# Two Silu stages of a selective-scan kernel put at one chunk with one instruction each, one logarithm and one transpose stage put at other chunks

## What was changed

The Silu of the convolution of item i and the Silu of the gate of item i-2 stand at the same chunk (20 modulo 64; the gate's stood at 16). Each is one instruction over 128x2048 where it was four over 128x512, and each is signalled once. The logarithm of the mean square stands at the chunk of the logarithms of the softplus (36 modulo 64; it stood at 49), and its exponential two chunks behind. Two of the four transposes of y, their multiplication with the gate and the first output projection stand one to four chunks later.

```diff
-        SILU_GATE = 80
-        RMS_LOG = -79
-        RMS = -77
+        RMS_LOG = LOGS - CHUNKS
+        RMS = RMS_LOG + 2
-        TURN = [82, 88, 97, 98]
-        TURN_OUT = [83, 90, 98, 99]
-        MO = [(83, 83), (92, 93), (98, 99), (100, 102)]
-        MO_OUT = [87, 94, 102, 105]
+        TURN = [85, 89, 97, 98]
+        TURN_OUT = [86, 90, 98, 99]
+        MO = [(87, 87), (92, 93), (98, 99), (100, 102)]
+        MO_OUT = [88, 94, 102, 105]
...
             def silu_conv(i):
-                for f in range(KI):
-                    act.wait_ge(conv_step, (i * KI + f + 1) * TAPS)
-                    act.activation(xm[:, f, :], xm[:, f, :], ACT.Silu).then_inc(xm_ready, 1)
+                act.wait_ge(conv_step, (i + 1) * KI * TAPS)
+                act.activation(xm[:, :, :], xm[:, :, :], ACT.Silu).then_inc(xm_ready, 1)
 
             def silu_gate(i):
                 act.wait_ge(bg_by_act, taken("gate", i, KI - 1))
-                for f in range(KI):
-                    act.activation(gate[:, f, :], gate[:, f, :], ACT.Silu).then_inc(gate_ready, 1)
+                act.activation(gate[:, :, :], gate[:, :, :], ACT.Silu).then_inc(gate_ready, 1)
...
-                for i, j in turns_of(c, [SILU_GATE]):
+                for i, j in turns_of(c, [SILU_CONV + 2 * CHUNKS]):
                     silu_gate(i)
...
                 for k in part(piece, XD, KI):
-                    pe.wait_ge(xm_ready, i * KI + k + 1)
+                    pe.wait_ge(xm_ready, i + 1)
...
                 if j == 0:
-                    dve.wait_ge(gate_ready, KI * (i + 1))
+                    dve.wait_ge(gate_ready, i + 1)
```

## The computation

```python
xz = rmsnorm(x) @ in_w.T + in_b
xm, res = jnp.split(xz, 2, axis=-1)
xm = silu(causal_conv4(xm) + conv_b)                  # "Silu of the convolution"
x_dbl = xm @ xp_w.T                                   # -> dt (64), B (16), C (16)
delta = softplus(x_dbl[..., :64] @ dt_w.T + dt_b)
h = h * exp(delta * A) + (delta * xm) * B             # a scan over time, per state
y = (h * C).sum(-1) + xm * D_ssm
y = y * silu(res)                                     # "Silu of the gate"
out = y @ out_w.T + out_b
```

## Where the time went without the edit

| | before |
|---|---|
| median of 3 runs | 3246.86 us |
| span of the profiled execution | 3242.6 us |
| ScalarE busy (60.6 %) | 1964.5 us |
| GpSimd busy (57 %) | 1840.7 us |
| VectorE busy (69 %) | 2224.5 us |
| TensorE busy (85 %) | 2770.4 us |
| busy in 902 to 1019 us: TensorE, VectorE, ScalarE, GpSimd | 101.46, 105.73, 104.00, 99.22 us of 117 |
| decays (L1011) in 900 to 1300 us | 219 |

### One profiled run, no edit

One profiled execution on the slowest core, in us unless ns is written; L12 is line 12 of the kernel. 1 busy time (PEld: TensorE's weight loads), 2 busy tenths in 40 slices (PEclk: granted clock), 3 DMA queues, 4 the chain that ended last, 5 costly groups with the idle time before them and its releaser, 6 DMA issues.

```text
span 3242.6 us, 46830 instructions
## 1 busy us (share of the span) xinstructions
PE 2770.4 (85%) x15574; PEld 2050.8 (63%) x15575; DVE 2224.5 (69%) x3185; ACT 1964.5 (61%) x3280; POOL 1840.7 (57%) x1920
## 2 busy tenths in 40 slices
PE   3878888888888888898897897989898699999985
PEld 1566666666666666666676675657557566666664
DVE  2798899888899888889889983444443533333337
ACT  4888889988888897898997872322322011211114
POOL 2799788889789888889878883011010122222225
PEclk9899999999999999999999998999997699999998
DMA  3011111111111111111111111011011112322114
GB/s 91 27 36 43 34 43 46 44 46 47 53 35 48 40 40 40 40 40 43 40 54 52 43 53 62 1 52 53 1 40 61 49 65 98 114 82 83 49 47 156
DMA packets 119744, 169.58 MB, mean 52 GB/s; under 512 B 13795, under 2 KB 78563, under 8 KB 119555
## 3 DMA queue, kind: packets, MB, share of 16 engines
q1 hardware_dynamic: 96562, 124.63, 12.5%
q10 hardware_dynamic: 16128, 23.78, 2.1%
q0 software_dynamic: 6864, 18.75, 1.8%
HBM read 131.20 MB, written 26.48 MB: 49 GB/s over the span
## 4 chain that ended last, share of the span: by engine, by line
PE 47%; POOL 21%; DVE 13%; issue 10%; ACT 7%; DMA 1%; SPq 1%; DVEq 0%; ACTq 0%; POOLq 0%
POOL arena L802 14%; PE psD L1186 13%; PE psD L1527 7%; DVE arena L1738 6%; PE psD L1304 5%; PE psA L1321 3%; POOL arena L786 3%; PE psA L1186 2%; POOL arena L774 2%; PE psD L1398 2%; ACT arena L1011 2%; PE psA L1518 2%; PE psD L1419 2%; PE psD L1261 1%; PE psD L1244 1%
## 5 line engine op out<-in xcount | busy, mean ns | idle before, releaser
L802 POOL TENSOR_TENSOR arena<-arena 128x512 f32<-128x512 f32 x1024 | 1128.0, 1123 | 10.5 <-POOL carry L798 0.2
L1304 PE MATMUL psD<-ident,arena 128*128 128x128 f32 x4096 | 650.6, 282 | 228.9 <-DVE arena L1738 207.4
L1304 PEld LDWEIGHTS psD<-ident,arena 128*128 128x128 f32 x4096 | 466.2, 143 | 549.1 <-DVE arena L1738 277.6
L1011 ACT ACTIVATE arena<-arena,negA 128x512 f32<-128x512 f32 x1024 | 712.9, 712 | 2.5 <-DVE arena L1738 1.8
L1738 DVE TENSOR_TENSOR_SCAN arena<-arena,carry,psD 128x512 f32<-128x512 f32 x512 | 634.9, 1268 | 50.8 <-PE psA L1321 45.9
L1738 DVE TENSOR_TENSOR_SCAN arena<-arena,psD 128x512 f32<-128x512 f32 x512 | 605.2, 1208 | 75.1 <-PE psA L1321 64.0
L1321 PE MATMUL psA<-ident,arena 128*128 128x128 f32 x4096 | 624.1, 275 | 13.6 <-POOL arena L802 13.4
L1001 ACT ACTIVATE arena<-arena,bc 128x512 f32<-128x512 f32 x640 | 456.4, 713 | 125.7 <-PE psD L1304 125.3
L1321 PEld LDWEIGHTS psA<-ident,arena 128*128 128x128 f32 x4096 | 482.7, 143 | 26.9 <-POOL arena L802 26.5
L1186 PE MATMUL psD<-arena 128*128 128x512 f32 (+4 forms) x1128 | 415.2, 509 | 52.2 <-POOL strip L748 31.9
L786 POOL TENSOR_SCALAR arena<-arena,bc 128x512 f32<-128x512 f32 x384 | 280.0, 729 | 263.0 <-PE psD L1304 259.4
(11 more groups left out here) (239 smaller groups left out, 3755.0 us busy)
## 6 DMA issues: line engine op xcount, KB each, us to landing
arena<-c_dram SPq DMA_DIRECT2D x256, 256.0 KB, 3.3
arena<-in_W ACTq DMA_DIRECT2D x16, 1024.0 KB, 6.3
write_w_sb<-write_w_sb SPq DMA_DIRECT2D x72, 128.0 KB, 2.0
arena<-in_x SPq DMA_DIRECT2D x8, 1024.0 KB, 7.3
arena<-ys_dram SPq DMA_DIRECT2D x16, 512.0 KB, 4.9
arena<-x_dram SPq DMA_DIRECT2D x7, 1024.0 KB, 5.3
x_dram<-arena SPq DMA_DIRECT2D x8, 512.0 KB, 3.1
o_dram<-arena SPq DMA_DIRECT2D x32, 128.0 KB, 1.7
```

Source lines behind the costliest of these rows:

```text
L802: pool.tensor_tensor(h_ring[:, c % H_SLOTS, :], h_ring[:, c % H_SLOTS, :], c_rows[:, v % C_SLOTS, :], ALU.mult).then_inc(c_weighed, 1)
L1011: act.activation(da_ring[:, c % DA_SLOTS, :], dt[:, i % 2, f, :], ACT.Exp, scale=negA[:, f, n:n + 1]).then_inc(da_ready, 1)
L1304: mm = pe.transpose(psD[:, c % FILL_BANKS, j * P:(j + 1) * P], g[:, (c // KI) % 2, j, c % KI * P:(c % KI + 1) * P], ident[:, :])
```

## Timing with the edit

The changed kernel took 3305.1 us (median of 4 runs, 3303.64 to 3308.27) beside 3246.05 us for the kernel before (4 runs, 3225.53 to 3249.0): ratio 1.02, 95 % interval 1.0158 to 1.0243. It is 59 us slower. One of the four executions before, at 3225.53 us, was 20 us quicker than the other three, and two of the seven beside the last two experiments (3221.98 and 3223.31 us) lay as low, which widens the intervals.

A forecast was written before the change was run, and what follows sets the result against it. No engine alone bounds the scan: four, busy 85 to 90 %, wait for one another through short rings. Gains of 1.5 and 2 us less 1.2 were netted as about 2.2 us an item, 35 us in all: 3212 us, range 3172 to 3252.

The forecast's parts named there:

- loads and instructions are saved on ScalarE: ScalarE: four loads an item, 5.1 us, plus 0.6 us from single Silus; 5.7 us an item, some 90 us over 16.
- the logarithm's load lay on the path: Logarithm of the mean square on ScalarE: its load stands on the chain of waits; about 1.5 us of its pair counted.
- the gate's Silu with its loads stopped the others for about 2 us: Gate's Silu on ScalarE: its lump with loads stopped the other engines for perhaps 2 us, which the change removes.
- the longer wait for the convolution's Silu costs TensorE 1.2 us an item: Projection behind the convolution: begins 1.9 us after the Silu begins, not 0.74, so TensorE gives back about 1.2 us an item.
- the load, Silus and load at the convolution grow from 4.75 to about 6.4 us: ScalarE at the convolution: the lump of work there grows from 4.75 to about 6.4 us.
- The later transposes of y crowd the same chunks on TensorE, but stay off the end: Moved y stage on TensorE: crowds the same chunks but stays off the end, the last two keeping their places; no size.
- The rival that the forecast named: At each convolution the scan starves 3 us more, removed lumps were covered; about 15 us slower, near 3262 us; slower: 0.15.

The follow-up runs named there:

- the last two experiments: Changed kernel with the first transpose of y one chunk earlier (84 for 85), 3298.02 us; kernel before with only the convolution's Silu as one instruction, 3275.07 us.

## Afterwards

### Why the prediction was wrong

The forecast was 3212 us, 35 us faster; the kernel took 3305.1 us against 3246.05 us, 59 us slower.

The main cause: the change took work off ScalarE and paid with longer waits on TensorE's chain into the scan, at one place of each item (one of the 16 passes over half a sequence, of 64 chunks each, one scan a chunk). Two of its parts did that. Moving two of the four transposes of y, the first one's product with the gate and the first output projection (the y stage) one to four chunks later, alone, made the kernel 44 us slower (3293.45 against 3249.26 us). Making the convolution's Silu one instruction cost 25 us alone (3275.07 against 3250.06 us), and 36 us within the change (3305.1 against 3269.2 us with that Silu in four again). What is left, the gate's Silu joined to the convolution's, its one instruction and the logarithm's place, gave about 24 us (3293.45 with only the y stage moved, 3269.2 with these added).

The sum 44 - 24 + 36 = 56 us is 3305.1 less 3249.26 us by its making and proves nothing further. The shares also depend on the order in which the parts are put in. With both Silus as one instruction and the logarithm moved, but the gate's Silu and the y stage at their old places, the kernel took 3277.84 us, 29 us slower, and moving those two added 27.

- That loads and instructions are saved on ScalarE (forecast 90 us over the scan): right in kind; ScalarE's busy time fell by 73.2 us. Of 64 loads, four an item, 56 went (142 to 86), which is 71.8 us; the single Silus, forecast at 0.6 us an item, left only the other 1.4 us. A load takes 1283 ns in both kernels, and one Silu over 2048 columns 1.9 us, as worked out. The Trainium skill (ScalarE: Activation LUTs, What ACT_TABLE_LOAD costs) gives 1283 ns for the load, which the trace agrees with, and about 1380 ns more for a drain at every switch. The trace shows no such time here, and the measurement decides: in the kernel before a decay ended at 946.94 us, the load began at 946.95 and the Silu at 948.25, with the instruction's 1.28 us between.
- That the logarithm's load lay on the path, worth 1.5 us an item, because it stood on the chain of waits: not so. Chunks 36 to 63 of an item, which hold its old place and its new one, took 51.52 us before and 51.38 after, 0.14 us an item. A link of a chain followed back from some instant is not yet time that is saved when it goes.
- That the gate's Silu with its loads stopped the others for about 2 us: about right in size. Joining it to the convolution's Silu, with its one instruction and the logarithm's place, gave 24 us, 1.5 us an item. The 1.4 us that chunks 18 and 19 of an item became shorter are not all its own: 0.7 of them came with the y stage moved alone.
- That the longer wait for the convolution's Silu costs TensorE 1.2 us an item: under-sized. It counted the length of the Silu from its start, 1.9 us instead of 0.74, but not that the start itself moves: three of the four had been allowed to run ahead of VectorE's last step of the convolution, and the single one waits for it, 0.5 us an item when this was the only edit (8.3 us in all) and 1.8 us within the change (28.2 us in all). TensorE's wait went from 6.9 to 29.5 us, and alone the single instruction made chunk 22 1.6 us longer, 25 us over the kernel; with the y stage behind it, 2.5 us.
- That the load, Silus and load at the convolution grow from 4.75 to about 6.4 us: under-sized, and in none of the terms of the sum. In the stretch read from the changed kernel they ran from 985.65 to 993.80 us, 8.15 us, as the wait of 1.86 us for VectorE stands among them. The terms that were counted, 1.5 and 2 less 1.2 us, make 2.3 and not 2.2 us an item.
- "The later transposes of y crowd the same chunks on TensorE, but stay off the end": this is the step that failed. It put the moved y stage at nothing, and alone that cost 44 us, 2.8 us an item. It looked at the end and not at the places where the stage stands in every item. The old tables gave the first output projection four chunks until VectorE read it, and had the first transpose ahead of the projection of the convolved tile; the new ones put the transpose behind the first half of that projection and the output projection behind all of it, with one chunk until each is read. VectorE runs in order, so its wait is a wait of the next scan. The wait for the transposes went from 16.0 to 56.9 us with this move alone, and to 74.6 us with the whole change; the wait for the output projections from 25.3 to 56.9 us.

The Trainium skill (PSUM — Partial Sum Buffer, Engine vs sequencer instructions) has the queues of ScalarE, VectorE and GpSimd as strict first in, first out, and TensorE's matmuls as running in program order. The traces agree: in the changed kernel VectorE sat 5.32 us ahead of its reader of y, which started at 996.58 us, and the next scan started only behind it, at 997.19 us.

The rival that the forecast named, a scan starved by 3 us at each convolution with the removed lumps covered by the lead, had the right place, but its price does not follow from its own term: 3 us an item over 16 items are 48 us, near 3295 us, and not 15 us and 3262. The single Silu alone measured 1.6 us an item; the rest of the 59 us came with the y stage, which the rival left out too.

What stays open: how the 44 us of the y stage split. Reading the output projection one chunk later gave back 10 us, putting the first transpose ahead of the projection 7 us; in the first the wait moved to the next scan, in the second partly to the gate's Silu (28.9 us). Both together, or a wider spread of the tables, were not tried. Nor was the gate's Silu joined with the y stage left where it was: the old table read the first product with the gate at chunk 19, ahead of the joined Silu at 20, so some move of it comes with the joining.

### What to carry to other kernels

When several instructions are merged into one, look at both ends: it starts when the last of its inputs is there, and its first reader gets it when all of it is done. If producer and reader were pipelined tile by tile, the merge can cost about the whole overlap, here 1.6 us an item, for a Silu 0.3 us shorter (1.91 us against 2.19).

In a schedule where every engine is in order, the chunks between a writer and its reader can be worth more than busy time, as here, where 73 us of ScalarE were saved and 59 us lost. Before a stage is moved, ask of each engine what stands directly ahead of the writer in its order, and what stands directly behind the reader. And a table of the mean length of each place in the loop, before and after, shows in one look where a change acts; here it cleared 56 of 64 chunks at once.

### What the runs showed of the hardware that was not expected

TensorE's granted clock fell around chunks 20 to 28 in 13 of 15 items after the change, for 1.3 to 3.4 us and once for 9.0 us, and in none before. The windows below show the longest, in the kernel after. Each line has the stretch; busy us and instructions of TensorE, its weight loads, VectorE, ScalarE and GpSimd; granted clock; DMA. TensorE is busy for 0.54 us of 2 in 982 to 984 us, and the clock is at half, its 1.2 GHz level, from 986 to 994 us at least:

```profile
979.00:982.00 3.00, 2.92 (x20) 1.98 (x19) 3.00 (x4) 1.54 (x3) 1.87 (x2) 1.00 0.25 87
982.00:984.00 2.00, 0.54 (x5) 0.30 (x3) 1.93 (x5) 1.86 (x3) 1.79 (x3) 1.00 0.00 0
...
986.00:988.00 2.00, 1.85 (x9) 1.59 (x9) 2.00 (x4) 0.93 (x1) 1.12 (x2) 0.50 0.00 0
...
992.00:994.00 2.00, 2.00 (x3) 0.57 (x3) 0.00 (x0) 1.97 (x3) 0.00 (x0) 0.50 0.04 8
...
997.00:1000.00 3.00, 3.00 (x21) 2.25 (x20) 2.63 (x3) 1.83 (x4) 3.00 (x5) 1.00 0.00 0
```

There the first half of the projection of the convolved tile took 3.70 us, against 1.93 us in the kernel with the single Silu alone, at full clock. Why the clock fell is open. The gap at 982 to 984 us is not enough to explain it, as the kernel before has such a gap, 0.12 us busy of 2, at the same place of the same item and kept the full clock:

```profile
951.00:953.00 2.00, 0.12 (x2) 0.12 (x2) 1.73 (x4) 1.99 (x3) 2.00 (x3) 1.00 0.00 0
```

The clock is not the main cause. Of the 15 stretches from chunk 20 to 28, two kept the full clock after the change; they took 18.71 and 18.53 us where the same stretches took 14.04 and 13.92 us before, a loss of 4.7 and 4.6 us against 5.3 us in the mean (5.4 without the first item, which has no y stage there). That leaves, as an estimate, 0.6 to 0.8 us an item, some 10 to 13 us, for the clock. With the y stage alone moved, the three of the other 14 stretches at full clock lost 3.7 us each, against 4.2 in the mean. And the single Silu alone lost its 25 us with TensorE at half clock for 0.24 us an item in chunks 16 to 27, against 0.26 us before.
